# First expert products of layer one from rounded halves, with the second layer's weights loaded in their place

### What is the reference?

```python
xn = _layernorm(x, axis=-1)
x = x + _L0_attn_ref(xn, ...) + _L0_ffn_ref(xn, ...)
xn = _layernorm(x, axis=-1)
x = x + _L1_attn_ref(xn, ...) + _L1_ffn_ref(xn, ...)
...
# in _L0_ffn_ref; _L1_ffn_ref has gelu and its own gates in the same places
h = jax.nn.silu(jnp.einsum('td,edf->tef', flat, w1) + b1)
y = jnp.einsum('tef,efd->ted', h, w2) + b2
out = jnp.einsum('te,ted->td', combine, y)
```

### What was edited?

In the first layer `up` uses the rounded halves too: GpSimd splits eight more experts' weights (`split.0` to `split.7`, ahead of the second layer's, now `split.8` to `split.15`), ScalarE rounds the tokens (`high_hid.0`, `.1`) and VectorE takes the rest (`hid_low.0`, `.1`). The raw weights and the `low` part share one place, which is now half as large; so the second layer's first weights are loaded in four parts by ScalarE's queue (`load_up`), each once the first layer has used the two experts before. One `fill.6` is added between `spread.5` and `turn_max.1`, the fills further on are moved, and the lists of TensorE, ScalarE, VectorE and GpSimd are reordered throughout; of these only the start is shown.

```diff
     "tensor": """
         fill.10 turn_x.0 fill.2 q.0 v.0 k.0 turn_n1.0 k.1 q.1 spread.0 spread.1 fill.3 spread.2 fill.1 spread.3 fill.1
-        mix.0 fill.2 scores.0 scores.1 spread.4 scores.2 scores.3 turn_max.0 spread.5 turn_max.1 spread.6 subtract.0
-        subtract.1 spread.7 scores.4 scores.5 turn_x.1 scores.6 scores.7 turn_hid.0 values.0 k.2 turn_max.2 up.0
-        turn_values.0 up.1 subtract.2 logits.0 up.2 turn_max.3 scores.8 v.1 up.3 subtract.3 scores.9 up.4 turn_n1.1
+        mix.0 fill.2 scores.0 scores.1 spread.4 scores.2 scores.3 turn_max.0 spread.5 fill.6 turn_max.1 spread.6
+        subtract.0 subtract.1 spread.7 scores.4 scores.5 turn_x.1 scores.6 scores.7 turn_hid.0 values.0 up.0 k.2
+        turn_max.2 up.1 logits.0 subtract.2 up.2 v.1 turn_values.0 scores.8 turn_max.3 up.3 scores.9 turn_n1.1
...
     "gpsimd": """
         root.0 copy_wk.0 root.1 far.0 spread_copy.0 mask.0 gain_n1.0 mask.1 half_b1.0 root.2 mask.2 shift.0 shift.1
-        root.3 root.4 mask.3 shift.2 shift.3 gain_n1.1 shift.4 root.5 mask.4 shift.5 shift.6 mask.5 shift.7 shift.8
-        mask.6 shift.9 place.0 shift.10 shift.11 mask.7 clear.2 shift.12 shift.13 root.6 shift.14 shift.15 split.0
-        split.1 clear.3 split.2 split.3 split.4 split.5 split.6 split.7 root.7 clear.4 root.8 gain_hid.2 clear.5
-        root.9 gain_hid.3 root.10 root.11
+        root.3 split.0 split.1 root.4 shift.2 split.2 mask.3 shift.3 gain_n1.1 shift.4 split.3 split.4 root.5 place.0
+        split.5 mask.4 split.6 shift.5 shift.6 split.7 mask.5 clear.2 shift.7 shift.8 mask.6 shift.9 shift.10 shift.11
+        mask.7 shift.12 root.6 shift.13 shift.14 shift.15 clear.3 split.8 split.9 split.10 split.11 split.12 split.13
+        split.14 root.7 split.15 clear.4 root.8 gain_hid.2 clear.5 root.9 root.10 gain_hid.3 root.11
...
-        with nc.sbuf_tensor("w1", [P, 2, E, F], f32) as w1:
+        with nc.sbuf_tensor("w1", [P, E, F], f32) as w1:
...
             for half in range(2):
-                for which in range(2):
-                    load_experts(sp, 1, which, half)
+                load_experts(sp, 1, 1, half)
...
+            def load_up(n):
+
+                e = BY_LOAD * n
+                act.wait_ge(up_done.sem, up_done.at(1, 2 * (e + BY_LOAD)))
+                act.dma_start(w1[:, e:e + BY_LOAD, :], a["L1_ffn_We1"][e:e + BY_LOAD].rearrange("e p f -> p e f")
+                              ).then_inc(up_loaded[1][n], 16)
...
-            def split_weights(e):
-
-                loaded = up_loaded[1][e // EARLY]
-                pool.wait_ge(loaded, counts[loaded])
-                pool.wait_ge(up_done.sem, up_done.at(1, 2 * e + 2))
-                raw, high, low = w1[:, 1, e, :], w1_parts[:, 0, e, :], w1_parts[:, 1, e, :]
+            def split_weights(n):
+
+                layer, e = divmod(n, E)
+                if layer == 0:
+                    pool.wait_ge(up_loaded[0][e // EARLY], counts[up_loaded[0][e // EARLY]])
+                else:
+                    pool.wait_ge(up_loaded[1][e // BY_LOAD], 16)
+                raw, low, high = w1[:, e, :], w1_parts[:, 0, e, :], w1_parts[:, 1, e, :]
...
             def up(i):
...
-                if layer_of(f) == 0:
-                    if e % EARLY == 0 and pair == 0:
-                        loaded = up_loaded[0][e // EARLY]
-                        pe.wait_ge(loaded, counts[loaded])
-                    if e == 0 and pair == 0:
-                        pe.wait_ge(hidT_out.sem, hidT_out.at(f, 1))
-                else:
-                    if f == B and pair == 0:
-                        pe.wait_ge(weights_low.sem, weights_low.at(e, 1))
-                    if e == 0 and pair == 0:
-                        pe.wait_ge(hid_high.sem, hid_high.at(f - B, 1))
+                if f % B == 0 and pair == 0:
+                    pe.wait_ge(weights_low.sem, weights_low.at(layer_of(f) * E + e, 1))
+                if e == 0 and pair == 0:
+                    pe.wait_ge(hid_high.sem, hid_high.at(f, 1))
...
-                    if layer_of(f) == 0:
-                        last = pe.matmul(dst, w1[:, 0, e, cut], hidT[:, f % B, :], start=True, stop=True)
-                        continue
-                    high, low = (w1_parts[:, n, e, cut] for n in range(2))
+                    low, high = (w1_parts[:, n, e, cut] for n in range(2))
                     pe.matmul(dst, high, hid_parts[:, f % B, 0, :], start=True, stop=False)
                     pe.matmul(dst, low, hid_parts[:, f % B, 0, :], start=False, stop=False)
```

More of the change, by code:

```diff
@@ L67 @@
 EARLY = E // 2
+LATER_LOADS = 4
+BY_LOAD = E // LATER_LOADS
 FAR_LEFT = -(-(L // T + LEFT - 1) // RHO) * RHO
@@ L89 @@
         fill.10 turn_x.0 fill.2 q.0 v.0 k.0 turn_n1.0 k.1 q.1 spread.0 spread.1 fill.3 spread.2 fill.1 spread.3 fill.1
-        mix.0 fill.2 scores.0 scores.1 spread.4 scores.2 scores.3 turn_max.0 spread.5 turn_max.1 spread.6 subtract.0
-        subtract.1 spread.7 scores.4 scores.5 turn_x.1 scores.6 scores.7 turn_hid.0 values.0 k.2 turn_max.2 up.0
-        turn_values.0 up.1 subtract.2 logits.0 up.2 turn_max.3 scores.8 v.1 up.3 subtract.3 scores.9 up.4 turn_n1.1
-        values.1 scores.10 mix.1 up.5 scores.11 turn_max.4 q.2 down.0 down.1 subtract.4 down.2 up.6 scores.12 up.7
@@ L94 @@
[L94 to L118, removed]
@@ L119 @@
-        down.56 down.57 up.63 down.58 down.59 down.60 down.61 down.62 down.63 turn_ao.5 o.5
+        mix.0 fill.2 scores.0 scores.1 spread.4 scores.2 scores.3 turn_max.0 spread.5 fill.6 turn_max.1 spread.6
+        subtract.0 subtract.1 spread.7 scores.4 scores.5 turn_x.1 scores.6 scores.7 turn_hid.0 values.0 up.0 k.2
+        turn_max.2 up.1 logits.0 subtract.2 up.2 v.1 turn_values.0 scores.8 turn_max.3 up.3 scores.9 turn_n1.1
+        subtract.3 up.4 turn_max.4 mix.1 values.1 up.5 scores.10 scores.11 subtract.4 q.2 down.0 down.1 down.2 up.6
@@ new lines @@
+        down.3 scores.12 up.7 scores.13 turn_hid.1 turn_max.5 up.8 down.4 q.3 down.5 down.6 up.9 spread.8 subtract.5
+        turn_max.6 down.7 turn_values.1 spread.9 up.10 scores.14 subtract.6 spread.10 scores.15 spread.11 down.8
+        down.9 scores.16 k.3 scores.17 turn_max.7 up.11 values.2 subtract.7 up.12 turn_max.8 spread.12 scores.18
+        scores.19 turn_values.2 subtract.8 spread.13 values.3 scores.20 turn_values.3 scores.21 turn_max.9 up.13
+        turn_ao.0 down.10 subtract.9 turn_max.10 spread.14 down.11 scores.22 spread.15 subtract.10 scores.23 o.0
@@ new lines @@
+        scores.24 turn_max.11 up.14 turn_gates.0 scores.25 down.12 subtract.11 up.15 down.13 scores.26 scores.27 up.16
+        b2.0 down.14 turn_max.12 down.15 up.17 logits.1 turn_max.13 subtract.12 values.4 up.18 subtract.13 scores.28
+        turn_x.2 scores.29 qk.2 up.19 scores.30 turn_values.4 scores.31 qk.3 up.20 turn_max.14 values.5 up.21
+        subtract.14 values.6 turn_max.15 up.22 v.2 turn_values.5 most.0 subtract.15 up.23 v.3 turn_values.6 values.7
+        most.1 most.2 down.16 down.17 up.24 down.18 most.3 up.25 down.19 most.4 most.5 down.20 down.21 most.6 most.7
@@ new lines @@
+        down.22 up.26 turn_gates.1 down.23 down.24 up.27 turn_most.2 most.8 most.9 down.25 most.10 up.28 b2.1 score.0
+        most.11 up.29 down.26 turn_values.7 most.12 most.13 up.30 down.27 up.31 score.1 most.14 down.28 down.29
+        turn_ao.1 score.2 score.3 values.8 most.15 o.1 down.30 down.31 turn_most.3 score.4 turn_values.8 score.5
+        values.9 score.6 score.7 values.10 fill.2 turn_x.3 turn_values.9 score.8 score.9 values.11 turn_values.10 v.4
+        turn_values.11 values.12 fill.1 turn_ao.2 score.10 score.11 o.2 turn_values.12 score.12 qk.4 score.13
@@ new lines @@
+        values.13 score.14 turn_hid.2 turn_values.13 score.15 values.14 logits.2 fill.4 fill.5 up.32 v.5 values.15
+        turn_values.14 up.33 most.16 qk.5 turn_values.15 up.34 most.17 most.18 down.32 up.35 down.33 most.19 up.36
+        turn_ao.3 most.20 most.21 down.34 up.37 o.3 most.22 most.23 up.38 turn_gates.2 down.35 b2.2 most.24 most.25
+        up.39 down.36 most.26 up.40 down.37 most.27 most.28 up.41 down.38 turn_most.4 most.29 up.42 down.39 most.30
+        most.31 up.43 down.40 down.41 score.16 score.17 down.42 down.43 score.18 score.19 turn_most.5 values.16
@@ new lines @@
+        score.20 score.21 turn_values.16 values.17 score.22 score.23 turn_values.17 values.18 score.24 score.25
+        turn_values.18 values.19 score.26 score.27 turn_values.19 values.20 score.28 score.29 turn_ao.4 turn_values.20
+        values.21 score.30 score.31 o.4 values.22 turn_values.21 up.44 up.45 up.46 up.47 turn_hid.3 turn_values.22
+        values.23 logits.3 up.48 down.44 up.49 up.50 down.45 down.46 up.51 down.47 up.52 down.48 up.53 up.54 up.55
+        down.49 up.56 up.57 turn_gates.3 down.50 down.51 up.58 up.59 b2.3 down.52 down.53 up.60 up.61 down.54
@@ L120 @@
+        turn_values.23 down.55 up.62 up.63 down.56 down.57 down.58 down.59 down.60 down.61 down.62 down.63 turn_ao.5
+        o.5
     """,
     "scalar": """
```

(93 more changed lines are left out.)

4 lines of the change are left out of this document (removed).

### What did one profiled run look like?

The page is one execution under the profiler, slowest core; times in us unless marked ns, Lnnn a source line. Parts: engine busy times, 40 slices in busy tenths (PEclk is TensorE's granted clock), DMA queues, the critical chain, the costliest instruction groups (busy, mean ns, idle before and its releaser), DMA issues.

```text
span 273.8 us, 6465 instructions; the slowest of 8 cores (268.8 to 273.8 us)
## 1 busy us (share of the span) xinstructions
PE 255.6 (93%) x2451; PEld 219.7 (80%) x2451; DVE 187.2 (68%) x476; ACT 158.2 (58%) x311; POOL 79.5 (29%) x86
## 2 busy tenths in 40 slices
PE   7598799999998999999999999989999999999992
PEld 5477588899987899888887787668888876999992
DVE  3368988898877658896999876367988514146125
ACT  2140237575645354869424779878244899998520
POOL 6293452252432644217932322030000001201001
PEclk9779799999999999999999999999999999999999
DMA  5799799000000000025210001043501000000000
GB/s 101 158 279 305 157 302 288 3 4 0 1 2 2 0 0 2 0 92 183 78 40 19 0 2 22 2 135 94 159 2 23 2 19 2 2 0 22 3 0 19
DMA packets 15118, 17.29 MB, mean 63 GB/s; under 512 B 2080, under 2 KB 10672, under 8 KB 15088
## 3 DMA queue, kind: packets, MB, share of 16 engines
q1 hardware_dynamic: 14288, 16.50, 21.9%
q10 hardware_dynamic: 800, 0.39, 0.6%
HBM read 14.00 MB, written 2.36 MB: 60 GB/s over the span
## 4 chain that ended last, share of the span: by engine, by line
PE 66%; DVE 17%; DMA 5%; issue 4%; ACT 4%; SPq 1%; ACTq 1%; POOL 0%; DVEq 0%; POOLq 0%
PE up_bank L1110 8%; PE down_bank L1135 8%; PE value_bank L1135 8%; DVE most L1367 7%; PE score L953 7%; PE value_bank L1020 4%; DMA wv<-in_L_attn_Wv 3%; PE small L885 3%; PE score L940 3%; PE score L1068 2%; ACT probs L612 2%; PE value_bank L1013 2%; DVE hT L1448 2%; PE score L994 2%; PE score L1054 2%
## 5 line engine op out<-in xcount | busy, mean ns | idle before, releaser
L612 ACT ACTIVATE probs<-score 128x1024 f32<-128x1024 f32 x48 | 47.9, 1025 | 22.7 <-PE score L994 18.1
L1367 DVE TENSOR_REDUCE most<-score 128x4 f32<-128x1024 f32 x32 | 38.1, 1221 | 3.7 <-PE score L1054 2.0
L739 POOL TENSOR_TENSOR rstd<-ve,half 128x2 f32<-128x2 f32 x12 | 8.9, 746 | 107.6 <-DVE ve L1267 107.5
L587 ACT ACTIVATE half_up<-up_bank,half_b 128x256 f32<-128x256 f32 x64 | 26.8, 472 | 20.1 <-PE up_bank L1110 13.7
L1110 PE MATMUL up_bank<-hidT,w 128*128 128x256 f32 x128 | 34.1, 389 | 0.9 <-ACT half_up L587 0.8
L1135 PE MATMUL value_bank<-w,hT 128*128 128x128 f32 x256 | 33.2, 277 | 0.0
L1135 PE MATMUL down_bank<-w,hT 128*128 128x128 f32 x256 | 33.1, 277 | 0.0
L1135 PEld LDWEIGHTS value_bank<-w,hT 128*128 128x128 f32 x256 | 30.9, 192 | 1.2
L1135 PEld LDWEIGHTS down_bank<-w,hT 128*128 128x128 f32 x256 | 30.7, 191 | 1.3 <-issue 0.4
L775 POOL TENSOR_TENSOR shift<-nm,const 16x512 fp32r<-16x512 f32 x16 | 18.3, 1142 | 44.5 <-DVE nm L1340 44.3
L1110 PEld LDWEIGHTS up_bank<-hidT,w 128*128 128x128 f32 x128 | 21.9, 190 | 5.0 <-ACT half_up L587 1.7
(11 more groups left out here) (187 smaller groups left out, 497.8 us busy)
## 6 DMA issues: line engine op xcount, KB each, us to landing
w<-in_L_ffn_w SPq DMA_DIRECT2D x2, 1024.0 KB, 12.7
w<-in_L_ffn_We SPq DMA_DIRECT2D x2, 1024.0 KB, 12.1
by_head<-halves SPq DMA_DIRECT2D x8, 256.0 KB, 2.6
ks<-by_head SPq DMA_DIRECT2D x12, 128.0 KB, 2.9
qs<-by_head SPq DMA_DIRECT2D x12, 128.0 KB, 3.1
qs<-mostT SPq DMA_DIRECT2D x4, 128.0 KB, 2.7
rows<-in_rows SPq DMA_DIRECT2D x1, 448.0 KB, 6.4
rows<-in_rows SPq DMA_DIRECT2D x1, 320.0 KB, 6.6
```

The costliest lines, as they stand in the source:

```text
L587: last = act.activation(half_up[:, i % 2, ft % 2, :], src, ACT.Identity, scale=0.5, bias=half_b1[:, at])
L612: act.activation(probs[:, x % KEPT, :], src[:, :], ACT.Exp, scale=SCALE).then_inc(probs_ready.sem, 1)
L1367: v.tensor_reduce(most[:, att % 2, :, PAIR * jp:PAIR * jp + PAIR, g].rearrange("p t e -> p e t"), score_of(("most", m)).rearrange("p (e t ...
```

### How fast was the old version?

| what | value |
|---|---|
| time, median of 3 runs | 273.56 us (273.35 to 274.66) |
| the profiled execution | 275.59 us; span of its slowest core 273.8 us |
| spans of the eight cores | 268.8 to 273.8 us |
| TensorE (PE) busy | 255.6 us, 93% |
| VectorE (DVE) busy | 187.2 us, 68% |
| ScalarE (ACT) busy | 158.2 us, 58% |
| GpSimd (POOL) busy | 79.5 us, 29% |
| first expert products of layer one (L1110) | 34.1 us busy, 128 records |
| share of the chain that ended last | PE 66%, DVE 17%, DMA 5% |

### Faster or slower?

Slower: a run takes 4.0% more time than it did.

The changed kernel takes 285.2 us (median of 5 runs), the kernel before 274.03 us beside it: a ratio of 1.0399 (95% interval 1.0359 to 1.0439), 11.2 us more. One of the five runs, at 299.33 us, had two cores at a clock of 0.88 and is left out of the ratio. All eight cores are slower: 275.7 to 283.3 us in the profiled execution, against 268.8 to 273.8 us.

A forecast was written before the change was run, and what follows sets the result against it. TensorE was taken to set the pace from 40 us to the first layer's end, except around 129 to 150 us (VectorE). Sum: 273.56 - 1.7 (rounded products) - 0.3 (fills) = 271.6 us, range 269.0 to 274.9 us.

The forecast's parts named there:

- What bounds the stretch: From 40 us to the first layer's end TensorE's products set the pace; VectorE's maxima only around 129 to 150 us.
- The splits on GpSimd: Eight added splits of 1.9 us, 15 us in all, from before the first expert product; GpSimd mostly idles, so nothing counted.
- The rival named: Splits delay attention's masks and shifts on GpSimd by 0.5 us each: 4 us more, 275.6 us; slower by over 0.5%: 0.17.
- The rounded products: First layer's 32 first expert products: 0.80 instead of 0.87 us each, 2.2 us; about eight give nothing, leaving 1.7 us.
- The fills: Six idle TensorE products at about 25 us: cost up to 1.3 us, clock gain at most 7 x 0.19 = 1.3; net gain 0.3.
- The late loads: Second layer's first weights load while transfer engines are nearly idle, 25 us or more before use: nothing counted.
- The reordering: The new order of the engines' queues was counted as nothing.

### Why was the prediction wrong?

It said 271.6 us, faster; measured were 285.2 us, slower. The main cause is that GpSimd's eight added splits work on data while VectorE works, and stretch VectorE's instructions by some 6 us in all.

**What bounds the stretch: half right.** It said that TensorE sets the pace from 40 us on. So it was before the change, but on the other engines there was little to spare: VectorE was busy 25.69 of the 30 us from 34 to 64 us on core 0.

**The splits on GpSimd, counted as nothing: this step failed, and it is the main cause.** The argument was that GpSimd idles for most of the stretch. The eight splits of 1.9 us cost 7.0 us: with them left out of the changed kernel, and all else as it was, it took 278.2 instead of 285.2 us. They cost it in the main through VectorE, not through GpSimd's queue. With the queue held up for 2.0 us at each of the eight places, but without data, the kernel took 278.96 us. So 6.2 of the 7.0 us hang on the data work; the 0.8 us that are left for the queue lie within the intervals. What the data work does is seen in VectorE's busy time, in the mean of the eight cores: 198.9 us in the changed kernel, and 192.7 us for the same 478 instructions with the queue only held. It is seen in single instructions too: `x` (a sum of two tiles in SBUF) took 1010 ns beside a split and 427 without, `ve` (a single small input) 961 and 171 ns, while `pm` and `most`, two maxima over PSUM, stayed at 701 to 703 and 1221 to 1222 ns. On core 0 VectorE became the engine that sets the pace from 38 to 64 us. ScalarE took over the ninth of the 32 first expert products there at 66.8 us, against 60.7 us before the change, 61.5 us without the splits and 61.7 us with the queue only held.

Not every stretched instruction is the splits' doing. `hT`, the product of tanh and half with two inputs in SBUF, went from 768 to 863 ns with the change, but took 854 ns with the queue only held: there GpSimd's masks, which both kernels make, met it.

The Trainium skill says on its page "SBUF — State Buffer", section "Who interferes with whom", that VectorE and GpSimd share a pair of ports, that a VectorE instruction with two SBUF inputs contends with a GpSimd instruction that reads SBUF, as do some with one input, and that whoever comes first blocks the other for the whole instruction. The trace agrees in which instructions were stretched and which not: on the eight cores of the changed kernel no group of like instructions with an input in PSUM has one over 1.3 times as long as its shortest, while `ve` goes from 168 to 972 ns. That it is a port was not measured here.

**The rival named: right place, wrong way.** It said that the splits would delay the masks and shifts behind them in GpSimd's queue by 0.5 us each, 4 us in all. In the changed kernel that was about 0.8 us in all, no more than the noise. It is real in another order: in the kernel before, with two splits just ahead of a root that VectorE waits for, holding the queue at the splits' length cost 2.4 us, and the real splits 8.4 us (283.0 on 274.58 us).

**The rounded products, 0.07 us each, 1.7 us in all: the trace agrees, the gain is not proved.** At full clock one takes 0.71 us to the next product's start, where the full-precision one took 0.87; the forecast had 0.80, from a block whose first product took longer to get going. With new orders, late loads and no splits the kernel took 278.2 us with rounded products and 279.57 us with full-precision ones, a gain of 1.4 us inside overlapping intervals. In the changed kernel TensorE no longer set the pace from 38 to 64 us, where some six of the 32 lie, so there they could bring little.

**The fills, a net gain of 0.3 us: the clock came on five cores of eight, its gain didn't show.** With the six idle products and the new order the granted clock from 27 to 34 us went from 0.81 to 1.00 on core 3; three cores stayed at 0.76 to 0.81. But TensorE then worked 6.05 us on core 3 and not the full 7, so the stretch had another limit. Neither the fills' price nor their effect was measured without the new order.

**The late loads, counted as nothing: failed, 2.8 us.** The argument was that the transfer engines are nearly idle and that there are 25 us to spare before the use. But the first use is the split on GpSimd, not the product. The new orders with late loads took 279.57 us and with early loads 276.77 us. On the trace two things go with it. The longest transfer of the maxima, which the next scores need, took 4.0 to 5.1 us over the eight cores instead of 3.2 to 3.7, and one of 4.0 us lay on the chain of a core. And the second layer's splits waited for the loads (16.2 us of waits in the changed kernel on its slowest core) and so began at 133 to 137 us instead of 123 to 128 us. That both go with the loss is seen; that they make it, and how the 2.8 us divide between them, was not tried.

**The reordering, counted as nothing: failed by about 2 us.** The kernel before with only orders and fills new took 276.77 us beside 274.94 us, ratio 1.0076 (1.0044 to 1.0107). Its trace has a lead: with the same 476 instructions VectorE was busy 192.4 us instead of 187.3, without one added split. Counting what an instruction takes over the shortest tenth of its kind, an estimate, the new order brought it from 3.3 to 4.9 us beside GpSimd's masks, from 1.8 to 3.5 us beside its shifts and from 1.0 to 2.8 us beside the second layer's splits. Which of the moved steps costs the time was not tried.

Together: 7.0 for the splits, 2.8 for the late loads, 1.8 for the order, less 1.4 for the rounded products make 10.2 of the 11.2 us. The rest is about the difference between the kernel before in two comparisons (274.94 and 274.03 us). The runs form a chain in which each difference begins where the last one ends, so that the sum comes out doesn't confirm its parts; each part stands on its own pair of runs.

### What carries over to other kernels?

An idle GpSimd is not free room: before work is moved there, look at which VectorE instructions run at the same time and whether all their inputs are in SBUF, and ask how much VectorE has to spare, not how much GpSimd has. Judge it by the sum of VectorE's busy time: a single instruction can give its time back while GpSimd's other work meets the next one. A gain forecast at 0.07 us on each of 32 products was bought with 15 us of work beside an engine that was 86% busy; set the two against each other first. A load that is moved late is not free because the transfer engines are idle on average: look at the short transfers on the chain that it will meet, and at the work that waits for it and where that lands.

### What did the runs show of the hardware?

- GpSimd's counting up of a semaphore takes about 84 ns each (6.76 us for 80), so 24 of them make a clean delay of 2.0 us that touches no data. Eight such empty holds cost the changed kernel 0.8 us, within the noise; eight splits, of 2.0 to 2.5 us each, cost it 7.0 us.
- Only some VectorE instructions are stretched by GpSimd's work on data. One with a single input of two numbers per partition (`ve`, a TENSOR_SCALAR) went from 171 to 961 ns beside a split; the maxima that read PSUM changed by under 1% (701 to 703 and 1221 to 1222 ns).
- A split and a mask do the same to them. The kernel's order decides which instruction is met, and so VectorE's busy time: reordering alone took it from 187.3 to 192.4 us.
